# TensorE's signals for finished pairs and ranks, moved from the last matmul to a drain behind it

## What was changed

TensorE's last matmul of a pair and its last matmul of a rank no longer increment the semaphore. A drain instruction is issued right behind each, and the drain carries the increment. There are 208 drains for pairs and 104 for ranks. Everything else is as it was.

```diff
-                        pe.matmul(acc[:, R_AT:R_AT + RANKS], lower_b[:, :], block_hot[:, h, :, :].rearrange("p t k -> p (t k)"), start=False, stop=True)                          .then_inc(ranked.h, 1)
+                        pe.matmul(acc[:, R_AT:R_AT + RANKS], lower_b[:, :], block_hot[:, h, :, :].rearrange("p t k -> p (t k)"), start=False, stop=True)
+                        pe.drain().then_inc(ranked.h, 1)
...
-                            last = pe.matmul(acc[:, o2 + W:o2 + 2 * W], ones_b[:, :],
+                            pe.matmul(acc[:, o2 + W:o2 + 2 * W], ones_b[:, :],
                                              win_hot[:, v + j, :].bitcast(BF16).rearrange("p (w k) -> p w k", k=2)[:, :, 1:2],
                                              start=j == 0, stop=j == 1)
-                        last.then_inc(pair_done.h, 1)
+                        pe.drain().then_inc(pair_done.h, 1)
```

## The program it belongs to

```python
edge_index = jnp.stack([src, dst])
h = jnp.maximum(_layernorm(x, axis=-1), 0.0)
x = x + _L0_gnn_ref(h, edge_index, edge_attr_128, ...)   # edge_attr summed at both ends of every edge
...
x = x + _L1_gnn_ref(h, edge_index, edge_attr_128, ...)   # edge_attr summed at the edge's end
...
x = x + _L2_gnn_ref(h, edge_index, ...)                  # two graph convolutions
...
x = x + _L3_gnn_ref(h, edge_index, edge_attr_128, ...)   # messages from both nodes and the edge, averaged
```

## Where the time went without the edit

| | us |
|---|---|
| median of 3 runs | 1658.61 |
| lowest, highest | 1643.76, 1662.3 |
| the profiled execution's own time | 1648.45 |
| its span in the profile | 1646.6 |
| TensorE matmuls, busy | 1340.7 (81%) |
| TensorE weight loads, busy | 1103.1 (67%) |
| VectorE, busy | 885.9 (54%) |
| ScalarE, busy | 677.6 (41%) |
| GpSimd, busy | 694.9 (42%) |
| granted TensorE clock, mean | 0.838 of full |

### Its profile

One profiled execution on the slowest core, in us unless ns is written; L12 is line 12 of the kernel. 1 busy time (PEld: TensorE's weight loads), 2 busy tenths in 40 slices (PEclk: granted clock), 3 DMA queues, 4 the chain that ended last, 5 costly groups with the idle time before them and its releaser, 6 DMA issues. The chain is left out here.

```text
span 1646.6 us, 32660 instructions
## 1 busy us (share of the span) xinstructions
PE 1340.7 (81%) x9827; PEld 1103.1 (67%) x9828; DVE 885.9 (54%) x3068; ACT 677.6 (41%) x1822; POOL 694.9 (42%) x720
## 2 busy tenths in 40 slices
PE   6777878888887788884867999948878888788887
PEld 3445544666665677673844998537878788788776
DVE  6655556546554565557767644615444455445444
ACT  7434334656665565546932210402222222222222
POOL 4656556555545555551000000444545455455440
PEclk9788677879888787776977999769888888898898
DMA  6552231334334353444740000546555556655630
GB/s 197 175 160 83 80 91 49 109 105 119 104 109 119 106 152 114 130 121 123 227 1 41 2 2 1 169 111 171 150 143 150 130 154 154 154 143 139 154 105 23
DMA packets 249545, 188.17 MB, mean 114 GB/s; under 512 B 44345, under 2 KB 227120, under 8 KB 249232
## 3 DMA queue, kind: packets, MB, share of 16 engines
q1 hardware_dynamic: 214442, 136.43, 31.8%
q0 software_dynamic: 22656, 46.87, 9.7%
q10 hardware_dynamic: 12264, 2.70, 0.8%
HBM read 139.70 MB, written 44.28 MB: 112 GB/s over the span
## 5 line engine op out<-in xcount | busy, mean ns | idle before, releaser
L2597 POOL DMA_INDIRECT between<-p_table,src_g x292 | 286.0, 980 | 558.6 <-DMA p_table<-n_nm 293.9
L978 POOL DMA_INDIRECT rows_by_block<-h_t,mean_bc x312 | 303.0, 971 | 244.7 <-issue 88.7
L1111 DVE TENSOR_TENSOR between<-between,acc 128x600 f32 x208 | 161.8, 778 | 228.8 <-remote 172.8
L2739 ACT ACTIVATE between<-acc 128x384 f32<-128x384 f32 (+2 forms) x156 | 72.6, 465 | 414.4 <-remote 160.8
L468 PE MATMUL acc<-ones_b 128*128 128x128 bf16 (+1 forms) x941 | 189.9, 328 | 54.6 <-issue 19.4
L1243 PE MATMUL acc<-n_nm 128*128 128x384 bf16 (+1 forms) x832 | 173.6, 334 | 33.4 <-issue 22.7
L1220 PE MATMUL acc<-weights,x_nm 128*128 128x128 f32 (+1 forms) x586 | 142.4, 400 | 16.2 <-issue 12.1
L1243 PEld LDWEIGHTS acc<-n_nm 128*128 128x128 bf16 x832 | 81.8, 108 | 100.4 <-issue 60.1
L468 PEld LDWEIGHTS acc<-ones_b 128*128 128x128 bf16 x941 | 81.9, 108 | 96.8 <-issue 83.4
L2844 PE MATMUL acc<-weights,between 128*128 128x128 f32 x584 | 140.4, 324 | 4.1 <-issue 3.9
L978 POOL DMA_INDIRECT rows_by_block<-agg_sum,mean_bc x104 | 100.9, 970 | 96.6 <-DMA agg_sum<-in_edge_attr 31.6
(11 more groups left out here) (293 smaller groups left out, 2894.6 us busy)
## 6 DMA issues: line engine op xcount, KB each, us to landing
h_t<-in_edge_attr SPq DMA_DIRECT2D x78, 256.0 KB
between<-in_edge_attr SPq DMA_DIRECT2D x36, 512.0 KB
between<-in_dst SPq DMA_DIRECT2D x36, 288.0 KB
n_nm<-rows_by_block SPq DMA_DIRECT2D x69, 130.0 KB
h_t<-rows_by_block SPq DMA_DIRECT2D x34, 260.0 KB, 3.6
by_dst<-q_whole_table SPq DMA_DIRECT2D x138, 64.0 KB
x_nm<-rows_by_block SPq DMA_DIRECT2D x30, 260.0 KB
agg_sum<-in_edge_attr SPq DMA_DIRECT2D x25, 256.0 KB
```

Source lines behind the costliest of these rows:

```text
L978: pool.indirect_dma_start(rows_by_block, bass.IndirectOffsetOnAxis(ap=place_in_table[:, t:t + 1], axis=0), row_group(g)[:, j, :], None).th ...
L1111: dve.tensor_tensor(between[:, :, bass.ds(first, W)], between[:, :, bass.ds(first, W)], acc[:, o:o + NB * WS].rearrange("p (b w) -> p b w" ...
L2597: pool.indirect_dma_start(got[:, q, j * D:(j + 1) * D], None, p_table, bass.IndirectOffsetOnAxis(ap=src_g[:, n * G + j:n * G + j + 1], axi ...
```

## Timing with the edit

Change in run time: +7.7%.

With the drains the kernel takes 1784.11 us (median of 10 runs, 1772.53 to 1804.63) against 1656.04 us (1643.76 to 1665.0) before: 1.0775 times as long, with a 95% interval of 1.0737 to 1.0813, some 128 us. The prediction was 1687 us, with a range of 1655 to 1722 us.

A forecast was written before the change was run, and what follows sets the result against it. The prediction took TensorE to bound the scatter; 312 drains would open 43 us of weight loads, of which two thirds, 28 us, stay on the path: 1687 us, about 1.7% slower, with a range of 1655 to 1722 us.

The forecast's parts named there:

- TensorE sets the pace of the scatter: Scatter stage: TensorE is busy 83 to 86 us of every 100, VectorE only 56 to 59, so VectorE waits for pairs.
- what it loses shows at the end: The later stages start on the scatter's results, so time TensorE loses in the scatter lengthens the whole kernel.
- a drain holds the queue until the matmuls ahead of it are done: Behind 208 pairs and 104 ranks, each drain was expected to hold TensorE's queue until earlier matmuls are through.
- the signals' own delay needs no term: Signals of pairs and ranks come a little later, but three pairs may be in flight, so nothing was counted.
- the idle time ahead of weight loads might swallow the drains: Rival: existing idle, 79.9 us at pairs' first products and 42.0 us at ones, absorbs drains; near 1660 us; within 1% 0.30.
- 43 us of open weight loads: TensorE's next weight load starts after each drain and lies open: 208 x 0.15 + 104 x 0.11 = 43 us.
- two thirds of it on the path, 28 us: Some of the 43 us falls into TensorE's idle time, 14 to 17 us in 100; 28 us stay on the path.
- short gaps of 0.11 to 0.15 us: Open time taken for the weight load behind each drain in the scatter: 0.15 us for a pair, 0.11 us for a rank.

## Looking back

### Why the prediction was wrong

The main cause of the measured 128 us: the 312 drains stop TensorE's sequencer, which reads its instructions and queues them, until the queued matmuls are done, so that it loses its lead of about 2 us at each pair and each rank. With that, gaps stand behind the drains, and TensorE spends more time at its lower clock. In the scatter TensorE's matmuls, as many as before, take 94 us longer (611 to 705 us), because the mean granted clock fell from 0.81 to 0.72, and its idle time grows by 36 us. That the holds cost this is shown by runs; by which of their gaps they lower the clock is not.

Point by point:

- That TensorE sets the pace of the scatter, and that what it loses shows at the end, was right: the stage ends 130 us later, and the measured loss is 128 us.
- That a drain holds the queue until the matmuls ahead of it are done, was right. A drain lasts 2.3 us (median) behind a pair, a second drain right behind it 13 ns. With no drain, but with TensorE's queue waiting for the signal of its own last matmul at the same 312 places, the kernel took 1.051 times as long as before: two thirds of the loss come from the hold alone.
- That the signals' own delay needs no term, was right: with the drains kept and the signals put back on the matmuls the loss was 1.074.
- That the idle time ahead of weight loads might swallow the drains, the prediction's way to no change, held for the short gaps alone: those up to 0.9 us made 57.1 us in sum before and 60.8 us after, when nearly all stood behind drains. The longer ones grew from 76.9 to 110.8 us, the idle time ahead of the weight loads grew with them, and the clock fell.
- The step that failed is the sum: 43 us of open weight loads, two thirds of it on the path, 28 us, and nothing else. That the 28 us are near the 36 us by which TensorE's idle time grew is luck: the sum priced short gaps of 0.11 to 0.15 us, which grew by 3.7 us in all, while 33.9 us came in gaps over 0.9 us, for which it had no term. The larger missing term is the granted clock, which the prediction left where it was. The matmul of 384 columns takes 323 ns at the full clock (2.4 GHz) and 502 ns at the lower (1.2 GHz), as it did before (324 and 520 ns); what grew is the time at the lower level, from about 287 to about 496 us of the scatter, in about as many stretches (40 and 41) of about 12 us each instead of 7. That made the matmuls 94 us longer, more than three times the sum.

The clock was in sight: it changed level within the scatter already, with a mean of 0.81, and short matmuls of ones stand in the code between the pairs. With more of them the clock rose, from 0.72 to 0.82 with the drains and to 0.89 without; they cost 55 us without drains and some 16 us with them. But the drains lowered the clock then, too, and the two kernels still differed by about 91 us. So no run held the clock still while the drains were put in, and how the loss would split at a fixed clock is open. A kernel with drains behind the pairs alone (1.055 times the time before) had more idle time, 221 us, at a clock of 0.76 in its profile. Open as well: what the longest holds wait for. Some gaps last up to 7.2 us with drains and 5.6 us with plain waits, and none of the rows names a cause; nor is it known why the stages behind the scatter took 11 us longer in the one profile.

### What to carry to other kernels

Let the last matmul carry the signal: a drain, or a wait of TensorE for its own result, takes the sequencer's lead away each time, and here cost about 0.4 us of device time per drain (128 us by 312) and 0.27 us per wait (0.0506 x 1686 us by 312), where the prediction's open weight loads came to a quarter of that. When TensorE sets the pace and its granted clock already goes up and down, price a new hold twice, once as idle time and once as the matmuls that may then run at the lower clock; compare busy time at equal instruction counts, not the busy share, which barely moved (81% to 80%).

### What the runs showed of the hardware

TensorE's sequencer runs ahead of its array by about 2 us in this stage, with the drains in place: their records have medians of 2.29 us behind pairs and 1.81 us behind ranks. Beyond the hold itself a drain leaves a longer gap than a wait on a semaphore that the last matmul sets, 0.23 us against 0.06 us in the median over 104 ranks.

In the scatter, holds of the queue left the number of falls of the clock about as it was and made each stretch at the lower level longer: 40 stretches of about 7 us before, 41 of about 12 us with drains, 39 of about 11 us with plain waits in place of the drains. With more matmuls of ones it was 29 of about 6 us without drains and 27 of about 13 us with them.

The modelled end of a matmul can lie microseconds ahead of its signal. In the kernel with the drains:

```profile
446.10 0.20 PE L1255 MATMUL acc<-agg_sum,ones_b 128*128 128x24 bf16 x2
...
452.73 0.78 DVE L1111 TENSOR_TENSOR between<-between,acc 128x600 f32 x1 [6.39 <-PEq L1258]
452.79 0.90 PEld L1221 LDWEIGHTS acc<-weights,x_nm 128*128 128x128 f32 x3 [6.59 <-issue]
```

The pair's last matmul ends at 446.30 us by the record, but the drain's signal lets VectorE go at 452.73 us. It takes no drain for that. In the kernel without drains, in which TensorE waits for the signal of its own last matmul, the same is seen:

```profile
457.88 0.20 PE L1255 MATMUL acc<-agg_sum,ones_b 128*128 128x24 bf16 x2
...
463.70 0.77 PE L1221 MATMUL acc<-weights,x_nm 128*128 128x241 f32 x1 [5.62 <-remote]
463.77 0.78 DVE L1111 TENSOR_TENSOR between<-between,acc 128x600 f32 x1 [5.34 <-remote]
```

The pair's last matmul ends at 458.08 us by the record, and VectorE, which waits for that matmul's signal, starts at 463.77 us (the view names no releaser for it). So some of the time counted as idle behind a hold may be matmuls that still ran. Before the change TensorE had slow stretches, too, in which its matmuls came one at a time; whether they have the same cause is not shown:

```profile
501.28 0.31 PE L1251 MATMUL acc<-agg_sum,h_t 128*128 128x24 f32 x2 [1.07 <-issue]
502.73 0.18 PE L1251 MATMUL acc<-agg_sum,h_t 128*128 128x24 f32 x1 [1.14 <-issue]
504.17 0.19 PE L1254 MATMUL acc<-agg_sum,ones_b 128*128 128x24 bf16 x1 [1.26 <-issue]
506.26 0.18 PE L1254 MATMUL acc<-agg_sum,ones_b 128*128 128x24 bf16 x1 [1.91 <-issue]
```

None of these four waits for another engine, and yet more than a microsecond lies before each. The Trainium skill, "Perfetto Trace Analysis", section "Tensor Engine Instruction (MATMUL, LD_WEIGHTS)", says that the end of a matmul is estimated, not observed; the 6.4 us and 5.7 us above agree, and are the reason to read TensorE's progress by who was released, not by where its bars end.
